# A decoder layer on one core: layer-norm passes and weight sums moved from VectorE to ScalarE, with a new order on every engine

## The chip, the cores and the metric

The kernel runs on one core of one Trainium2 chip. The metric is the device time of one execution in microseconds (us), the median of several runs. A core has a matmul engine (TensorE, PE in the profile), three elementwise engines (VectorE or DVE, ScalarE or ACT, GpSimd or POOL) and SyncE (SP), which here only issues DMAs. Each engine executes its own list of instructions strictly in order; between engines there are semaphores.

## The reference

x is 32 sequences of 64 rows of 256 numbers. The layer adds three things to x, one after the other, each computed from the layer norm of what there is so far:

```
x = x + self_attention(layernorm(x))        # 16 heads of 16, causal, softmax
x = x + cross_attention(layernorm(x), ctx)  # biases, key mask, scores clipped, result scaled and layer-normed
x = x + ffn(layernorm(x))                   # down(silu(a) * b), both products with quantised operands
layernorm(x) = (x - mean) / sqrt(var + 1e-5)
```

In the FFN each row of activations is rounded to 8 bits against its largest magnitude, and each weight matrix is rounded to -1, 0 or 1 times the mean of its magnitudes:

```
scale = clip(mean(abs(w)), 1e-5);  wq = clip(round(w / scale), -1, 1) * scale
```

So the sum of abs(w) over all weights must be known before the first FFN product.

## The kernel before, in words

The 2048 rows are 16 tiles of 128 rows (two sequences each). A tile n goes through some fifty small steps, each a function do_NAME(n). In the order of its data they are:

- stage A, self attention: statsA and mvA (mean and variance, VectorE), vepsA and rstdA (var + eps, its power of -0.5, GpSimd), xnA (normalise, VectorE, L1013), xn_t_A (transpose, PE), xnT_A (copy out of PSUM, ScalarE), q1, k1, v1 (PE), qT, kbd0, kbd1, v1_00 to v1_11 (ScalarE), scores (PE), negmax, sub0, sub1 (VectorE), expA0, expA1 (ScalarE), sumA, rsumA (VectorE), probN0, probN1 (GpSimd), p_t_0, p_t_1 (PE), pT0, pT1 (ScalarE), pvA (PE), oTA (ScalarE), yA (PE), x1 (residual, VectorE);
- stage B, cross attention: statsB, mvB, vepsB, rstdB, xnB (L1064), xn_t_B, xnT_B, q2, k2, v2 and their evacuations, stB (scores), expB, clip, pvB, rsumB, onB, o_t_B, oTB, yB, then yD, the statistics D, uD and x2;
- stage C, the FFN: the statistics C, xcC, amax and a few one-column operations, xr (the rounded activations, L1153), xq_t, xqT, up0, up1 (PE), tanh0, tanh1 (ScalarE), u0, h0, u1, h1, hmax0, hmax1, hs1 to hs4 (VectorE), hr, h_t, hT, down, fin, and the store.

Several tiles are under way at once: most buffers exist twice, xin six times, and the eight PSUM banks are handed out by tables (XT_A, QK_1 and so on), one entry a tile. The order of the work on each engine is a list of such calls, written out by hand for each engine (in `block.tensor`, `block.vector`, `block.scalar`, `block.gpsimd`, `block.sync`); nothing is scheduled at run time. A step waits on semaphores for its inputs; some waits stand between the calls, and guard a PSUM bank that is used again.

The weights of the FFN are summed once (weight_sum, L981, three pieces of 128x2048), the totals are brought together by two matmuls (L823, L824), and weight_scales, one rounding pass for each piece and `quantise` follow. PE's list also has hold_clock(n, bank): n matmuls of 128x128 whose result nobody reads (L677), put where PE would else stand idle.

Of the kernel before, what the change touches and what calls it, by code (L numbers as in the profile page):

```python
# [1372 lines left out]
```

## Time and profile before

| | us |
|---|---|
| median of 3 runs (296.78 to 298.64) | 298.39 |
| the profiled execution | 297.6 |
| its span, first to last instruction | 295.7 |
| PE busy, fillers included | 273.6 |
| VectorE busy | 258.8 |
| ScalarE busy | 213.4 |
| GpSimd busy | 125.7 |

Busy time is the union of an engine's instructions, so two that overlap count once, while the time of a group of instructions is the sum of their durations. A wait in the profile is idle time of an engine just before an instruction, put down to the event that released it. DMA matters at the start only: 7.6 of the 12.7 MB move in the first 45 us.

### The profile page before, as it was taken

How to read it: one execution, taken by the hardware profiler on the slowest of the kernel's cores; microseconds unless marked ns; L12 is line 12 of the kernel's file. 1: busy time of each engine (PE TensorE's matmuls, PEld its weight loads, DVE VectorE, ACT ScalarE, POOL GpSimd, SP SyncE). 2: the span in 40 equal slices, each digit the busy share in tenths (PEclk: the TensorE clock that was granted, in tenths of full speed). 3: DMA queues.
4: the chain of work that ended last, by engine and by line, in shares of the span. 5: the costliest groups of instructions: out<-in, count | busy, mean ns of one | idle time of the engine just before them, and what ended most of it. 6: DMA issues, size and time to landing. Idle time of an engine off the chain costs nothing.

```text
span 295.7 us, 9519 instructions
## 1 busy us (share of the span) xinstructions
PE 273.6 (93%) x3855; PEld 223.2 (75%) x3872; DVE 258.8 (88%) x696; ACT 213.4 (72%) x469; POOL 125.7 (43%) x215
## 2 busy tenths in 40 slices
PE   6988789999999999799999999899999999979785
PEld 6877577887888788597787788688787786567564
DVE  2569999999699799698998997898998999998991
ACT  2575569788678887786696889579786886655543
POOL 7222367466738225554343542532354624322100
PEclk9999999999999999999999999999999999979999
DMA  7980010001011001001000010000020000001001
GB/s 229 400 349 6 2 37 22 18 5 35 4 23 34 21 20 55 0 21 38 19 29 12 0 40 20 20 0 20 21 55 3 18 3 20 20 1 38 0 20 38
DMA packets 8683, 12.68 MB, mean 43 GB/s; under 512 B 1088, under 2 KB 7232, under 8 KB 8384
## 3 DMA queue, kind: packets, MB, share of 16 engines
q1 hardware_dynamic: 7344, 10.10, 10.3%
q10 hardware_dynamic: 1296, 1.98, 1.9%
q8 instruction: 31, 0.51, 0.7%
q14 instruction: 12, 0.10, 0.1%
HBM read 9.97 MB, written 2.10 MB: 41 GB/s over the span
## 4 chain that ended last, share of the span: by engine, by line
PE 39%; DVE 38%; ACT 10%; issue 5%; DMA 5%; ACTq 1%; POOL 1%; POOLq 0%; DVEq 0%
PE psum L617 12%; PE psum L623 8%; PE psum L629 5%; PE psum L671 3%; PE psum L645 3%; DMA ctx_sb<-in_ctxT 3%; DVE negmax L1018 3%; PE psum L663 3%; DVE wabs L981 2%; DVE hh L1163 2%; DMA xin<-in_xs 2%; DVE hh L1158 2%; DVE hh L1177 2%; DVE sumA L1033 2%; DVE x L1103 2%
## 5 line engine op out<-in xcount | busy, mean ns | idle before, releaser
L299 POOL TENSOR_TENSOR probN<-probA,rsumA 128x512 f32<-128x512 f32 x16 | 17.0, 1062 | 37.1 <-DVE rsumA L1038 37.1
L671 PE MATMUL psum<-wgu_q,xqT 128*128 128x512 bf16 x111 | 28.4, 379 | 3.5 <-issue 0.8
L536 ACT ACTIVATE hr<-hh,codedc,hsc 128x1024 f32<-128x1024 f32 x16 | 19.9, 1242 | 5.2 <-DVE hsc L1206 5.0
L1018 DVE TENSOR_REDUCE negmax<-psum 128x16 f32<-128x1024 f32 x16 | 19.4, 1215 | 3.8 <-PE psum L645 3.8
L677 PE MATMUL psum<-identb 128*128 128x128 bf16 x278 | 20.1, 239 | 2.5 <-POOL roundc L258 2.5
L327 POOL TENSOR_SCALAR probB<-expB,hi_all 128x1024 f32<-128x1024 f32 x16 | 18.1, 1128 | 10.1 <-ACT expB L509 10.0
L671 PEld LDWEIGHTS psum<-wgu_q,xqT 128*128 128x128 bf16 x128 | 11.5, 98 | 13.4 <-DVE hh L1177 0.9
L1033 DVE TENSOR_REDUCE sumA<-probA 128x16 f32<-128x1024 f32 x16 | 19.3, 1208 | 2.4 <-ACT probA L444 2.4
L677 PEld LDWEIGHTS psum<-identb 128*128 128x128 bf16 x278 | 19.1, 109 | 2.7 <-POOL roundc L258 2.4
L663 PEld LDWEIGHTS psum<-vB,probB 128*64 128x64 f32 x512 | 16.2, 138 | 6.5 <-DVE hh L1163 2.3
L332 POOL TENSOR_SCALAR vepsD<-mvD 128x1 f32<-128x1 f32 x16 | 5.8, 360 | 35.4 <-DVE mvD L1090 35.3
L663 PE MATMUL psum<-vB,probB 128*64 128x34 f32 x512 | 18.0, 225 | 2.5 <-DVE hh L1163 1.8
L541 ACT ACTIVATE hT<-psum 128x1024 bf16<-128x1024 int16 x16 | 16.4, 1023 | 4.9 <-PE psum L629 4.8
L322 POOL TENSOR_TENSOR x1b<-x,vectors_sb 128x256 f32<-128x256 f32 x16 | 11.8, 738 | 17.2 <-DVE x L1103 15.4
L629 PE MATMUL psum<-ident,probN 128*128 128x128 f32 x128 | 18.4, 277 | 0.5 <-ACT expB L509 0.5
L623 PE MATMUL psum<-xnTA,wq 128*128 128x128 f32 x128 | 17.6, 281 | 1.3 <-ACT xnTA L408 0.8
L623 PEld LDWEIGHTS psum<-xnTA,wq 128*128 128x128 f32 x128 | 15.8, 191 | 3.0 <-ACT xnTA L408 1.2
L509 ACT ACTIVATE expB<-psum 128x1024 f32<-128x1024 f32 x16 | 16.5, 1030 | 1.6 <-PE psum L645 1.4
L623 PE MATMUL psum<-ctx_sb,wk 128*128 128x128 f32 x128 | 17.3, 278 | 0.4 <-DMA ctx_sb<-in_ctxT 0.4
L617 PE MATMUL psum<-wdn_q,hT 128*128 128x256 bf16 x128 | 16.9, 275 | 0.8 <-ACT hT L541 0.8
L623 PE MATMUL psum<-xnTA,wk 128*128 128x128 f32 x128 | 17.6, 280 | 0.0
L623 PE MATMUL psum<-xnTB,wq 128*128 128x128 f32 x128 | 17.3, 278 | 0.0
(152 smaller groups left out, 842.5 us busy)
## 6 DMA issues: line engine op xcount, KB each, us to landing
xin<-in_xs SPq DMA_DIRECT2D x16, 128.0 KB, 2.9
wgu_f<-in_wgu SPq DMA_DIRECT2D x1, 2048.0 KB, 14.1
out<-fin SPq DMA_DIRECT2D x16, 128.0 KB, 1.7
ctx_sb<-in_ctxT SPq DMA_DIRECT2D x13, 128.0 KB, 2.2
wdn_f<-in_wdn SPq DMA_DIRECT2D x1, 1024.0 KB, 15.9
vectors_sb<-in_vectors ACTq DMA_DIRECT2D x1, 514.5 KB, 8.4
wv<-in_wv ACTq DMA_DIRECT2D x2, 256.0 KB, 5.5
wk<-in_wk SPq DMA_DIRECT2D x2, 256.0 KB, 5.0
```

Of the source, the lines that this page charges most:

```text
L299: pool.tensor_tensor(probN(n)[:, 0:8], exp_rows(n)[:, 0:8], rsumA(n)[:, 0:8].unsqueeze(2).broadcast_to([P, H // 2, S]), ALU.mult)\
L327: pool.tensor_scalar(probB(n)[:], expB(n)[:], hi_all[:, n:n + 1], E_LO, ALU.min, ALU.max)\
L509: act.activation(expB(n)[:], score_banks(SC_B[n]), ACT.Exp, scale=SCALE)\
L536: act.activation(hr(n)[:], hh(n)[:], ACT.Identity, bias=codedc[:], scale=hsc(n)[:, 2:3])\
L617: last = pe.matmul(dst, x[:, c, :], w[:, c, :], start=(c == 0), stop=(c == n - 1))
L623: last = pe.matmul(dst[:, o * P:(o + 1) * P], w[:, c, o * P:(o + 1) * P], x[:, c, :], start=(c == 0), stop=(c == CC - 1))
L629: last = pe.transpose(dst[:, c * P:(c + 1) * P], src[:, c * P:(c + 1) * P], idt[:])
L663: last = pe.matmul(bank(k)[h * S:(h + 1) * S, n * VW:(n + 1) * VW], prob[:, n % PC, (n // PC) * P + h * S:(n // PC) * P + (h + 1) * S], v[ ...
L671: last = pe.matmul(bank(k), x[:, c, :], wgu_q[:, c, f0:f0 + HALF], start=(c == 0), stop=(c == CC - 1))
L677: pe.matmul(bank(free, P), identb[:], identb[:], start=True, stop=True)
L1018: dve.tensor_reduce(negmax(n)[:].rearrange("p (r m) -> p r m", r=PC), score_rows(SC_A[n]), AX.X, ALU.max, negate=True)\
L1033: dve.tensor_reduce(sumA(n)[:], probA(n)[:].rearrange("p r (m k) -> p (r m) k", k=S), AX.X, ALU.add)\
```

## The change

Five things change.

1. xnA(n) and xnB(n) are done by ScalarE, as Identity(scale * x + bias) with scale = rstd and bias = shift. GpSimd gets a new one-column operation for each, do_shiftA and do_shiftB: shift = -mean * rstd.
2. The three sums of magnitudes are done by ScalarE, as Abs with a running sum (accum_out). The magnitudes themselves are written into wgu_q or wdn_q, which the quantisation overwrites later.
3. Several evacuations that had shared the wait or the signal of a neighbour have their own (kbd0, qT, v1_01, v1_10, qbd00 and others), so that they may stand in any order; PE waits for a few more semaphores.
4. The lists of calls of all five engines and the tables of PSUM banks are new.
5. The counts of filler matmuls differ: behind the first 64, before 13, 22, 75, 10, 34, 15, 30, 15, now 13, 74, 12, 41, 15, 16, 15.

The core of the diff (what is left out is the same kind of line, new semaphores and signals, and the lists of calls):

```diff
+            def do_shiftA(n):
+                pool.wait_ge(sems["rstdA"], n + 1)
+                pool.tensor_scalar(shiftA(n)[:], mvA(n)[:, 0:1], rstdA(n)[:], -1.0, ALU.mult, ALU.mult)\
+                    .then_inc(sems["shiftA"], 1)
...
+            def do_xnA(n):
+                act.wait_ge(sems["shiftA"], n + 1)
+                if n >= 2:
+                    act.wait_ge(sems["xn_t_A"], n - 1)
+                act.activation(xnA(n)[:], xin(n)[:], ACT.Identity, bias=shiftA(n)[:], scale=rstdA(n)[:])\
+                    .then_inc(sems["xnA_ready"], 1)
...
+            def do_xnB(n):
+                act.wait_ge(sems["shiftB"], n + 1)
+                act.activation(xnB(n)[:], x1(n)[:], ACT.Identity, bias=shiftB(n)[:], scale=rstdB(n)[:])\
+                    .then_inc(sems["xnB_ready"], 1)
...
+            act.activation(wgu_q[:, 1], wgu_f[:, 1], ACT.Abs, accum_out=wabs[:, 2:3]).then_inc(s_wsum, 1)
+            do_expA0(0); do_qT(2); do_kbd0(2); do_kbd1(2); do_expA1(1)
+            act.wait_ge(s_w["wdn"], 16)
+            act.activation(wdn_q[:], wdn_f[:], ACT.Abs, accum_out=wabs[:, 1:2]).then_inc(s_wsum, 1)
+            do_expA0(1); do_xnA(5); do_xnT_A(3)
+            act.wait_ge(s_w["wgu"], 16)
+            act.activation(wgu_q[:, 0], wgu_f[:, 0], ACT.Abs, accum_out=wabs[:, 0:1]).then_inc(s_wsum, 1)
...
             def do_scores(n):
+                pe.wait_ge(sems["kbd0_ready"], n + 1)
                 pe.wait_ge(sems["kbd1_ready"], n + 1)
+                pe.wait_ge(sems["qT_ready"], n + 1)
...
-            def do_xnA(n):
-                dve.wait_ge(sems["rstdA"], n + 1)
-                if n >= 2:
-                    dve.wait_ge(sems["xn_t_A"], n - 1)
-                dve.tensor_scalar(xnA(n)[:], xin(n)[:], mvA(n)[:, 0:1], rstdA(n)[:], ALU.subtract, ALU.mult)\
-                    .then_inc(sems["xnA_ready"], 1)
...
-            dve.wait_ge(s_w["wgu"], 16)
-            weight_sum(wgu_f[:, 1], AX.X, 2)
-            do_sumA(0); do_negmax(1); do_rsumA(0); do_sub0(1); do_sub1(1); do_xnA(5)
```

Three places show what the new lists do.

**ScalarE in the head.** probA is the exponentials of a tile (expA0, expA1), wabs the weight sums, probT pT0 and pT1, oTA the evacuated attention output. Before, the same stretch, from the first probT on:

```order
L449 ACTIVATE probT<-psum 128x512
L454 ACTIVATE probT<-psum 128x512
L459 ACTIVATE oTA<-psum 128x256
L426 ACTIVATE vA<-psum 64x8x16
L432 ACTIVATE vA<-psum 64x8x16
L429 ACTIVATE vA<-psum 64x8x16
L435 ACTIVATE vA<-psum 64x8x16
L440 ACTIVATE probA<-scA 128x512
L444 ACTIVATE probA<-scA 128x512
L408 ACTIVATE xnTA<-psum 128x256
```

Now, from the second tile's first exponentials on:

```order
L480 ACTIVATE probA<-scA 128x512
L605 ACTIVATE wdn_q,wabs<-wdn_f 128x2048
L475 ACTIVATE probA<-scA 128x512
L428 ACTIVATE xnA<-xin,shiftA,rstdA 128x256
L433 ACTIVATE xnTA<-psum 128x256
L608 ACTIVATE wgu_q,wabs<-wgu_f 128x2048
L490 ACTIVATE probT<-psum 128x512
...
L611 ACTIVATE wgu_f<-wgu_f,roundc,wrecip 128x2048
L495 ACTIVATE oTA<-psum 128x256
```

The sums of wdn and of the second gate piece stand between the exponentials of tile 1 and the first probT, and a 128x2048 rounding ahead of the first oTA; before, none of them was in ScalarE's list here.

**VectorE behind the last yB.** yD of tile 15 is the first step that reads it; hh_1 and hmax_1 are the MLP of tile 13. Before:

```order
L1080 SCALAR_TENSOR_TENSOR yD_1<-psum,rs_sb,bors 128x256
L1108 BN_STATS statsC_0<-x2_2 128x6
L1085 BN_STATS statsD_1<-yD_1 128x6
L1113 BN_AGGR mvC_0<-statsC_0 128x2
L1090 BN_AGGR mvD_1<-statsD_1 128x2
L1118 TENSOR_SCALAR xcC_0<-x2_2,mvC_0 128x256
L1095 SCALAR_TENSOR_TENSOR uD_1<-yD_1,mvD_1,vectors_sb 128x256
L1123 TENSOR_REDUCE amax_0<-xcC_0 128x1
L1158 SCALAR_TENSOR_TENSOR hh_1<-th_1,psum 128x512
L1163 TENSOR_TENSOR hh_1<-hh_1,psum 128x512
L1215 SCALAR_TENSOR_TENSOR fin_0<-psum,hsc_0,x2_0 128x256
L1168 TENSOR_REDUCE hmax_1<-hh_1 128x1
```

Now:

```order
L1133 SCALAR_TENSOR_TENSOR yD_1<-psum,rs_sb,bors 128x256
L1166 BN_AGGR mvC_0<-statsC_0 128x2
L1138 BN_STATS statsD_1<-yD_1 128x6
L1171 TENSOR_SCALAR xcC_0<-x2_2,mvC_0 128x256
L1143 BN_AGGR mvD_1<-statsD_1 128x2
L1176 TENSOR_REDUCE amax_0<-xcC_0 128x1
L1148 SCALAR_TENSOR_TENSOR uD_1<-yD_1,mvD_1,vectors_sb 128x256
L1182 TENSOR_SCALAR amax_0<-amax_0,rstdC_0 128x1
L1222 TENSOR_REDUCE hmax_1<-hh_1 128x1
L1192 TENSOR_SCALAR sx_0<-amax_0,wscale 128x1
L1156 SCALAR_TENSOR_TENSOR x2_0<-uD_1,rstdD_1,x1b_1 128x256
```

The 512-wide passes of tile 13 (L1158, L1163 and, further down, three more) stood behind yD_1; now only one, the reduction L1222, does.

**PE at the last yB** (L617 and L681 with wo,oTB). Before:

```order
L677 MATMUL psum<-identb 128x128 x22
L629 MATMUL psum<-ident,onB 128x128 x2
L617 MATMUL psum<-wdn_q,hT 128x256 x8
L617 MATMUL psum<-wo,oTB 128x256 x2
L629 MATMUL psum<-identb,xrC 128x128 x2
L629 MATMUL psum<-identb,hr 128x128 x8
L671 MATMUL psum<-wgu_q,xqT 128x512 x8
L617 MATMUL psum<-wdn_q,hT 128x256 x8
L677 MATMUL psum<-identb 128x128 x75
```

Now:

```order
L735 MATMUL psum<-wgu_q,xqT 128x512 x4
L693 MATMUL psum<-identb,hr 128x128 x8
L693 MATMUL psum<-ident,onB 128x128 x2
L681 MATMUL psum<-wdn_q,hT 128x256 x8
L681 MATMUL psum<-wo,oTB 128x256 x2
L741 MATMUL psum<-identb 128x128 x74
L693 MATMUL psum<-identb,xrC 128x128 x2
```

The products of tile 13 with the gate and up weights (L671, now L735) stood behind the last yB and stand ahead of it now, and 22 fillers are gone.

## Rows read from the trace of the kernel before

**Rows 1.** page, part 1: engine, busy us (share of the span), instructions

```profile
PE 273.6 (93%) x3855; PEld 223.2 (75%) x3872; DVE 258.8 (88%) x696; ACT 213.4 (72%) x469; POOL 125.7 (43%) x215
```

**Rows 2.** windows: stretch us, length, busy (x) per engine, PEclk, DMA share, GB/s

```profile
0.00:50.00 50.00, 42.62 (x593) 36.02 (x594) 38.75 (x72) 30.27 (x73) 24.63 (x53) 1.00 0.42 151
50.00:267.50 217.50, 208.80 (x2994) 169.72 (x3008) 198.81 (x561) 170.37 (x381) 98.49 (x156) 0.99 0.07 20
267.50:295.70 28.20, 22.21 (x272) 17.47 (x272) 21.26 (x65) 12.78 (x16) 2.61 (x6) 1.00 0.08 25
```

**Rows 3.** windows of line 677 alone, the filler matmuls, same columns

```profile
0.00:50.00 50.00, 5.67 (x64) 5.50 (x64) 1.00 0.42 151
50.00:267.50 217.50, 3.44 (x35) 3.20 (x35) 0.99 0.07 20
267.50:295.70 28.20, 10.97 (x179) 10.37 (x179) 1.00 0.08 25
```

**Rows 4.** waits of PE, 50 to 262 us: waiter, releaser, us, times, longest

```profile
PE psum L663 <- DVE hh L1163: 1.8, 1, 1.8
PE psum L645 <- DVE scA L1028: 1.3, 1, 1.3
...
PE psum L617 <- DVE hh L1163: 0.2, 1, 0.2
```

**Rows 5.** groups by line, VectorE: busy us, mean ns, idle before

```profile
L1013 DVE TENSOR_SCALAR xnA<-xin,mvA,rstdA 128x256 f32<-128x256 f32 x16 | 9.4, 590 | 2.8 <-POOL rstdA L294 2.8
L1064 DVE TENSOR_SCALAR xnB<-x,mvB,rstdB 128x256 f32<-128x256 f32 x16 | 8.4, 527 | 1.0 <-POOL rstdB L315 1.0
...
L981 DVE TENSOR_REDUCE wabs<-wgu_f 128x1 f32<-128x2048 f32 x2 | 4.6, 2278 | 0.0
```

**Rows 6.** tile xnA: ns min/median/max, first and last start

```profile
L1013 DVE TENSOR_SCALAR xnA<-xin,mvA,rstdA x16: 383/406/1191, 5.9 to 177.3; 128x256 f32<-128x256 f32 x16
```

**Rows 7.** groups by line, ScalarE, same columns as Rows 5

```profile
L536 ACT ACTIVATE hr<-hh,codedc,hsc 128x1024 f32<-128x1024 f32 x16 | 19.9, 1242 | 5.2 <-DVE hsc L1206 5.0
...
L473 ACT ACTIVATE qbd<-psum,bqm,head 128x128 f32<-128x128 f32 x16 | 7.3, 459 | 7.0 <-PE psum L623 6.6
...
L560 ACT ACTIVATE wdn_f<-wdn_f,roundc,wrecip 128x2048 f32<-128x2048 f32 x1 | 2.1, 2093 | 0.0
...
L398 ACT ACT_TABLE_LOAD x1 | 1.3, 1283 | 5.6 <-issue 5.6
```

**Rows 8.** timeline, ScalarE near 57 us: start us, us, engine, line

```profile
57.30 0.46 ACT L473 ACTIVATE qbd<-psum,bqm,head 128x128 f32<-128x128 f32 x1 [2.15 <-PE psum L623]
57.66 0.45 ACT L468 ACTIVATE qbd<-psum,bqm,head 128x128 f32<-128x128 f32 x1
```

**Rows 9.** groups by line, GpSimd, same columns as Rows 5

```profile
L310 POOL TENSOR_SCALAR vepsB<-mvB 128x1 f32<-128x1 f32 x16 | 4.0, 250 | 16.4 <-DVE mvB L1057 16.4
```

**Rows 10.** timeline, fillers, last yB, last xr, two MLP passes

```profile
262.80 2.55 PE L677 MATMUL psum<-identb 128*128 128x128 bf16 x22
...
266.63 1.03 PE L617 MATMUL psum<-wo,oTB 128*128 128x256 f32 x4
...
270.93 4.35 PE L677 MATMUL psum<-identb 128*128 128x128 bf16 x75
...
278.53 0.35 DVE L1153 TENSOR_SCALAR xrC<-xcC,sx 128x256 f32<-128x256 f32 x1
...
279.64 0.69 DVE L1163 TENSOR_TENSOR hh<-hh,psum 128x512 f32<-128x512 f32 x1
...
280.24 0.68 DVE L1172 SCALAR_TENSOR_TENSOR hh<-th,psum 128x512 f32<-128x512 f32 x1
```

**Rows 11.** groups by line, PE, same columns as Rows 5

```profile
L671 PE MATMUL psum<-wgu_q,xqT 128*128 128x512 bf16 x111 | 28.4, 379 | 3.5 <-issue 0.8 <-ACT xqT L520 0.7 <-DVE hh L1163 0.6
...
L617 PE MATMUL psum<-wdn_q,hT 128*128 128x256 bf16 x128 | 16.9, 275 | 0.8 <-ACT hT L541 0.8
...
L629 PE MATMUL psum<-identb,hr 128*128 128x128 bf16 x128 | 10.0, 222 | 0.9 <-ACT hr L536 0.6 <-DVE hh L1163 0.4
```

More of the change, by code:

```diff
@@ L113, in decoder_layer @@
         rstdA, rstdB, rstdC, rstdD = (ring("rstd" + s, [P, 1]) for s in "ABCD")
+        shiftA, shiftB = ring("shiftA", [P, 1]), ring("shiftB", [P, 1])
         xnTA, xnTB = ring("xnTA", [P, CC, P]), ring("xnTB", [P, CC, P])
@@ L467, in do_qbd00 @@
             def do_qbd00(n):
+                act.wait_ge(sems["q2_done"], n + 1)
                 act.activation(qbd(n)[:, 0, :, 0, :], bank(Q_2[n])[:, 0 * P:1 * P].rearrange("p (b q) -> p b q", b=NB),
-                                   ACT.Identity, bias=bqm[:, 0, 0:1], scale=head[:, 0:1])
+                                   ACT.Identity, bias=bqm[:, 0, 0:1], scale=head[:, 0:1])\
+                    .then_inc(sems["qbd00_ready"], 1)
             def do_qbd01(n):
@@ L473, in do_qbd01 @@
                 act.activation(qbd(n)[:, 0, :, 1, :], bank(Q_2[n])[:, 0 * P:1 * P].rearrange("p (b q) -> p b q", b=NB),
-                                   ACT.Identity, bias=bqm[:, 0, 1:2], scale=head[:, 1:2])
+                                   ACT.Identity, bias=bqm[:, 0, 1:2], scale=head[:, 1:2])\
+                    .then_inc(sems["qbd01_ready"], 1)
             def do_qbd10(n):
+                act.wait_ge(sems["q2_done"], n + 1)
                 act.activation(qbd(n)[:, 1, :, 0, :], bank(Q_2[n])[:, 1 * P:2 * P].rearrange("p (b q) -> p b q", b=NB),
@@ L481, in do_qbd11 @@
             def do_qbd11(n):
+                act.wait_ge(sems["q2_done"], n + 1)
                 act.activation(qbd(n)[:, 1, :, 1, :], bank(Q_2[n])[:, 1 * P:2 * P].rearrange("p (b q) -> p b q", b=NB),
-                                   ACT.Identity, bias=bqm[:, 1, 1:2], scale=head[:, 1:2])
+                                   ACT.Identity, bias=bqm[:, 1, 1:2], scale=head[:, 1:2])\
+                    .then_inc(sems["qbd11_ready"], 1)
             def do_kT0(n):
+                act.wait_ge(sems["k2_done"], n + 1)
                 act.activation(kT(n)[:, 0, :, :], bank(K_2[n])[:, 0 * P:1 * P].rearrange("p (b k) -> p b k", b=NB),
@@ L717, in do_pvA @@
             def do_pvA(n):
+                pe.wait_ge(sems["pT0_ready"], n + 1)
                 pe.wait_ge(sems["pT1_ready"], n + 1)
@@ L756, in do_stB @@
                 pe.wait_ge(sems["kT0_ready"], n + 1)
+                pe.wait_ge(sems["qbd01_ready"], n + 1)
+                pe.wait_ge(sems["qbd11_ready"], n + 1)
                 [scores(SC_B[n], kT(n), qbd(n), c, True) for c in range(CC)][-1]\
```

754 lines of the change are left out of this document (387 added, 367 removed).

## Prediction

> **What bounds the kernel now.** I read the page's busy shares first. PE stands at 93%, VectorE at 88%, ScalarE at 72%, GpSimd at 43% [rows 1]. PE's share holds filler: line 677 issues matmuls whose result nobody reads. I therefore cut the span at 50.0 and 267.5 us; at the second place the last output projection of the cross attention (yB of tile 15, 266.63 + 0.87) is done [rows 2, 3, 10]. Taking the fillers away, PE's real work is 42.62 - 5.67 = 36.95 us, 208.80 - 3.44 = 205.36 us and 22.21 - 10.97 = 11.24 us, together 253.55 us. The span of 295.7 us is that work plus four losses:
>
> - the first 7.9 us, before any activations are there;
> - 50.0 - 7.9 - 36.95 = 5.15 us in the rest of the head;
> - 217.5 - 205.36 = 12.14 us in the middle;
> - 28.2 - 11.24 = 16.96 us in the tail, the chain of the last tiles' MLP.
>
> So PE is the bound of the middle, but not a perfectly fed one, and the question is who starves it. In PE's own waits of the middle VectorE is the releaser eight times, 5.6 us in all, from 1.8 us down to 0.2 us [rows 4]. The fillers in the same stretch, another 3.44 us, stand where such a wait was foreseen; the 22 of them at 262.80 ran at 116 ns each against 58 ns for the 75 at 270.93, which is the lower of TensorE's two clock levels (1.2 against 2.4 GHz) after a stretch in which PE had waited for VectorE [rows 3, 4, 10]. That makes about 9.0 of the 12.1 us VectorE's doing. The chain through VectorE in the middle is the thing this change can shorten: 198.8 of 217.5 us there are busy on VectorE, 170.4 on ScalarE [rows 2].
>
> The profiled execution took 297.6 us, 1.9 us more than its span, and 0.8 us less than the median of the three runs. My sum is made against 295.7 + 1.9.
>
> **The change, part by part.**
>
> *VectorE loses* 16 xnA passes (9.4 us), 16 xnB passes (8.4 us) and three weight sums (3 x 2.28 = 6.8 us), 24.6 us in all [rows 5]. Uncontended an xnA takes 0.38 us and the worst took 1.19 us [rows 6]; at 0.38 each the relief is 12.2 + 6.8 = 19.0 us. I take 24.6 us, since the waiting with its neighbour goes as well. VectorE falls from 258.8 to 234.2 us, and in the middle, where about 24 of the 32 passes lie, by 24 x 0.56 = 13 us to 186 us.
>
> The spread from 0.38 to 1.19 us is a pass standing behind something. The Trainium skill, SBUF — State Buffer, section on who interferes with whom, says that VectorE in a two-port mode and GpSimd lock one port pair for a whole instruction. This case's 1.19 us pass agrees with it. By that rule GpSimd's short operations get shorter too; I add nothing for it.
>
> *ScalarE gains* 32 passes of 128x256 with a scale and a bias per partition. Such a pass takes 0.459 us for 128 elements and 1.242 us for 1024 [rows 7]; between them 256 elements come to 0.57 us. Two such neighbours start 0.36 us apart though each lasts 0.46 us, an overlap of 0.10 us [rows 8], so each new pass occupies the engine for 0.47 us: 32 x 0.47 = 15.0 us. The three sums read as many elements as the rounding of wdn_f, 2.09 us [rows 7]; none of the rows writes a running sum, so I bound one between 2.0 us and 2.4 us (a VectorE sum of the same size plus a little) and take 2.1 us. ScalarE goes to 213.4 + 15.0 + 6.3 = 234.7 us. In the middle it goes from 170.4 to 170.4 + 24 x 0.47 = 181.7 us, 84% of the stretch. A table load costs 1.28 us and there is one [rows 7]; the new order of ScalarE still holds one.
>
> *GpSimd gains* 32 one-column operations, shiftA and shiftB, at 0.25 us [rows 9]: 8 us on an engine that is 43% busy, but one more hop in the way from a tile's statistics to its transposes. With 0.57 against 0.41 us for the pass itself, each such way is about 0.4 us longer. It is hidden as long as the statistics are taken a tile ahead, as both orders do; without that cover it costs 32 x 0.4 = 13 us.
>
> *The head.* The bounds are a gain of 5.15 us (PE never idles) and a loss of 3 x 2.28 = 6.8 us (every sum becomes visible). In the new order of ScalarE the third sum stands ahead of the first probT, and the rounding of the gate weights ahead of the first oTA, where before it stood behind the second: 2.1 + 2.1 = 4.2 us exposed to PE. Against it stands the relief of VectorE, on which the softmax of the first tiles ran; half of its 6.8 us, 3.4 us, I count as visible. Net **+0.8 us**.
>
> *The middle.* Of VectorE's 9.0 us I expect half to go: its share of the stretch falls from 91% to 86%, ScalarE's rises from 78% to 84%, so some of the late VectorE results become late ScalarE results. Bounds: nothing gone, all 9.0 us gone. I take **-4.6 us**, leaving 7.5 us.
>
> *The tail.* The new PE order has up0 and up1 of tile 13, h_t and down of tile 12 ahead of the last yB. They move 28.4/16 + 10.0/16 + 16.9/16 = 3.5 us, and with the small xq_t 3.7 us, of PE work from the tail to the middle [rows 11]. Behind the last yB the new VectorE order has one 512-wide pass of tile 13 instead of six, at 0.60 us from start to start (279.64, 280.24), and neither fin of tile 12 nor the statistics of tile 14 [rows 10]: 3.0 + 0.7 (an estimate for the two, 0.35 us each, as the xr row) = 3.7 us less between the last yB, whose matmuls end at 267.5, and the xr of tile 15, which starts at 278.53 now. The tail becomes 24.5 us, the middle gets 3.7 us more work; net **0.0 us**. From xr of tile 15 on both orders hold the same twelve MLP passes. Bounds for the tail: -3.7 us if the moved work fills PE's idle time, +2 us if the fewer fillers (16 instead of 30 before the last h_t) leave PE at the lower clock.
>
> *Semaphores and the DMA queue.* The added waits on PE (kbd0_ready, qT_ready, pT0_ready, qbd01_ready, qbd11_ready) mostly name a neighbour of the event waited for already; I cost them at nothing, covered by those. SyncE's loads are re-ordered among themselves; nothing in the waits of PE names a load in the middle, so nothing is counted, and a late xin would show as a wait of statsA.
>
> **Sum:** 295.7 + 0.8 - 4.6 + 0.0 = 291.9 us of span, 293.8 us with the 1.9 us around it; against the median of 298.39 us that is -1.5%.
>
> **The rivals.**
>
> *No change.* PE's waits are set by what the order puts next to each other, not by how full VectorE is; the freed time only lengthens VectorE's idle time. For it: most of VectorE's waits on PE's path are single events, 1.8 and 1.3 us [rows 4], which a new order can recreate anywhere. Time: 295.7 + 0.8 + 1.9 = 298.4 us.
>
> *ScalarE becomes the bound (slower).* Place: the middle, where every evacuation that PE waits for (xnT, qT, kbd, probT, oT, qbd) queues behind new 0.47 us passes on an engine that runs in order. Price: if one of two passes reaches PE, 12 x 0.47 = 5.6 us, and nothing of VectorE's 9.0 us is won: 298.4 + 5.6 = 304.0 us. It decides from the point at which four in ten new waits of PE fall on a ScalarE result. Against it: 16% of ScalarE's middle stays free. The Trainium skill, ScalarE: Activation LUTs, rules for kernel authors, says to put additions and multiplications on VectorE, not ScalarE, as VectorE is faster per element. The trace agrees on the price, 0.38 against 0.57 us; by that rule the outcome is this rival.
>
> *VectorE was the whole cause.* All 9.0 us go: 295.7 + 0.8 - 9.0 + 1.9 = 289.4 us. For it: VectorE is 91% busy in the middle; against it: PE would be left with 3.1 us of idle time in 217 us.
>
> **How the numbers follow.** The forecast gets 0.45, no change 0.22, ScalarE as the bound 0.16, VectorE as the whole cause 0.17. The likeliest case's own range is 291 to 296.5 us. The range reaches into the fast case and half way to the slow one: 288 to 301 us, leaving out about 0.16. A difference of 1% (3 us) is about what a measurement of this kernel tells from none. Faster by more: 0.40 of the forecast and all of the fast case, 0.57. Within 1%: 0.04 of the forecast, 0.20 of no change and 0.01 of the slow case, 0.25. Slower: 0.15 and the rest of the others, 0.18.
>
> **What the new profile would show.** VectorE near 234 us and ScalarE near 235 us of busy time; xn passes of 0.57 us and sums of 2.1 us on ScalarE; GpSimd near 134 us. PE's time without fillers and work between 50 us and the end of the last yB near 7.5 us, with fewer and shorter waits for hh and scA. The last xr starting about 7.5 us behind the end of the last yB, not 11.0. The forecast is wrong if PE's waits name xnA, xnB, qT, kbd or probT for more than 6 us, if the first x1 comes later than now by over 3 us, or if that middle loss stays at 12 us.

## The result, and the profile after

The changed kernel takes 299.69 us (median of 11 runs, 297.62 to 302.90), the kernel before 297.1 us beside it (11 runs, 296.42 to 298.64). The ratio is 1.0079, with a 95% interval of 1.0051 to 1.0106: slower by 0.8%, where I had forecast 293.8 us. One of the 11 runs, the 302.90 us, lies in a slower state of the chip; such runs are left out of this and every other ratio. The profiled execution took 299.4 us for a span of 297.5 us. Its page, busy shares first, then busy tenths of PE, VectorE and ScalarE in 40 slices and the granted clock:

```profile
PE 274.6 (92%) x3826; PEld 222.2 (75%) x3844; DVE 240.5 (81%) x661; ACT 231.7 (78%) x507; POOL 132.5 (45%) x247
...
PE   6896876999999999999999999999999999998895
...
DVE  1456795459899979898898689999489998999992
ACT  1599966978997986898669969698947998884453
...
PEclk9999899999999999999999999999999999999999
```

The engines' loads came out nearly as worked out: VectorE 240.5 us (forecast 234.2), ScalarE 231.7 (234.7), GpSimd 132.5 (134) [rows 1]. VectorE lost 18.3 us, close to the 19.0 us of passes and sums without contention, where I had taken 24.6. The moved work on ScalarE, by line and form (count | busy us, mean ns):

```profile
L500 ACT ACTIVATE xnB<-x,shiftB,rstdB 128x256 f32<-128x256 f32 x16 | 9.6, 601 | 3.5 <-POOL shiftB L336 3.5
...
L428 ACT ACTIVATE xnA<-xin,shiftA,rstdA 128x256 f32<-128x256 f32 x16 | 9.4, 602 | 0.0
...
L602 ACT ACTIVATE wgu_q<-wgu_f 128x2048 bf16<-128x2048 f32 x1 | 1.9, 1916 | 0.0
...
L602 ACT ACTIVATION_READ_ACCUMULATOR wgu_q<-wgu_f 128x1 f32 x1 | 0.2, 207 | 0.0
```

A pass takes 0.60 us where I had 0.57, a sum 1.9 us with a read-out of its accumulator of 0.2 us behind it, 2.1 us as forecast. So the prices of the work were right and the time was not. Where PE lost it is in the slices: 6896876 at the start against nines later. PE's waits of the first 50 us (releaser: us in total, times, longest):

```profile
PE psum L681 <- ACT oTA L495: 4.1, 2, 3.3
PE psum L700 <- DVE scA L1086: 2.6, 1, 2.6
...
PE psum L693 <- DVE x L1107: 1.4, 1, 1.4
PE psum L681 <- DMA wv<-in_wv: 1.0, 1, 1.0
```

The same view of before has no wait for oTA:

```profile
PE psum L636 <- DVE scA L1028: 1.7, 2, 1.3
PE psum L655 <- ACT probT L454: 1.5, 2, 0.8
```

Cut at 60 us and at the end of the last yB, the windows are (span of the stretch, then busy time of each engine, with the granted clock behind):

```profile
0.00:60.00 60.00, 48.08 (x630) 41.09 (x638) 34.67 (x70) 44.39 (x100) 31.05 (x68) 0.97 0.35 129
60.00:274.14 214.14, 208.14 (x2975) 166.24 (x2977) 188.92 (x534) 177.33 (x396) 98.85 (x173) 1.00 0.07 21
274.14:297.50 23.36, 18.37 (x240) 14.92 (x238) 16.87 (x58) 9.98 (x12) 2.60 (x6) 1.00 0.07 24
```

Fillers (line 741) are 6.53, 1.06 and 10.47 us of it. That leaves 41.55 us of work done by 60 us. For the kernel before, PE alone, with fillers of 6.56, 2.55 and 10.97 us:

```profile
0.00:60.00 60.00, 52.22 (x708) 1.00 0.37 131
60.00:267.66 207.66, 199.36 (x2882) 0.99 0.07 20
267.66:295.70 28.04, 22.05 (x271) 1.00 0.08 25
```

By 60 us it has done 45.66 us of work. The changed kernel is 4.1 us behind there, and 1.8 us at the end of the span. These are two single executions. In other traces with the same order up to there, after's head had done 42.5 us of work by 60 us (the run with added VectorE passes below) and before's 44.6 us (the run with 96 repeated waits), so each side is known to about 1 us.

### The profile page after: what moved, and what is told of

The parts are those of the page before. It is cut to its first block, busy times and chain, and to the rows that moved or that the text cites. A ratio compares the mean times of both kernels' runs of the same rounds, so it can differ in the third digit from the quotient of the medians.

```text
span 297.5 us, 9567 instructions
## 1 busy us (share of the span) xinstructions
PE 274.6 (92%) x3826; PEld 222.2 (75%) x3844; DVE 240.5 (81%) x661; ACT 231.7 (78%) x507; POOL 132.5 (45%) x247
## 4 chain that ended last, share of the span: by engine, by line
PE 58%; ACT 17%; DVE 14%; issue 3%; POOL 3%; DMA 3%; ACTq 0%; POOLq 0%; DVEq 0%
PE psum L687 16%; PE psum L681 16%; PE psum L693 7%; PE psum L735 6%; PE psum L709 5%; PE psum L727 5%; DMA wv<-in_wv 3%; PE psum L719 2%; ACT hr L589 2%; PE psum L700 1%; ACT hT L594 1%; DVE negmax L1080 1%; ACT expB L562 1%; ACT probT L485 1%; DVE hh L1227 1%
## 5 line engine op out<-in xcount | busy, mean ns | idle before, releaser
L735 PE MATMUL psum<-wgu_q,xqT 128*128 128x512 bf16 x110 | 27.8, 379 | 2.3 <-ACT xqT L573 1.0
L314 POOL TENSOR_TENSOR probN<-probA,rsumA 128x512 f32<-128x512 f32 x16 | 16.7, 1042 | 17.6 <-DVE rsumA L1102 17.6
L308 POOL TENSOR_TENSOR probN<-probA,rsumA 128x512 f32<-128x512 f32 x16 | 17.7, 1106 | 12.2 <-DVE rsumA L1102 12.2
L693 PE MATMUL psum<-ident,probN 128*128 128x128 f32 x128 | 19.1, 280 | 2.0 <-DVE x L1107 1.4
L681 PE MATMUL psum<-wo,oTA 128*128 128x256 f32 x64 | 17.1, 390 | 4.1 <-ACT oTA L495 4.1
L735 PEld LDWEIGHTS psum<-wgu_q,xqT 128*128 128x128 bf16 x128 | 11.7, 98 | 11.7 <-ACT xqT L573 0.9
L741 PE MATMUL psum<-identb 128*128 128x128 bf16 x250 | 18.1, 240 | 2.5 <-POOL roundc L260 2.5
L741 PEld LDWEIGHTS psum<-identb 128*128 128x128 bf16 x250 | 17.2, 110 | 2.9 <-POOL roundc L260 2.5
L681 PE MATMUL psum<-wv,ctx_sb 128*128 128x256 f32 x64 | 17.1, 389 | 1.7 <-DMA wv<-in_wv 1.0
L681 PE MATMUL psum<-wdn_q,hT 128*128 128x256 bf16 x128 | 16.7, 273 | 2.1 <-ACT hT L594 1.9
L687 PE MATMUL psum<-xnTA,wq 128*128 128x128 f32 x128 | 18.4, 289 | 0.0
L693 PEld LDWEIGHTS psum<-ident,probN 128*128 128x128 f32 x128 | 14.5, 142 | 4.5 <-DVE x L1107 1.6
```

The source lines that it names most:

```text
L681: last = pe.matmul(dst, x[:, c, :], w[:, c, :], start=(c == 0), stop=(c == n - 1))
L687: last = pe.matmul(dst[:, o * P:(o + 1) * P], w[:, c, o * P:(o + 1) * P], x[:, c, :], start=(c == 0), stop=(c == CC - 1))
L693: last = pe.transpose(dst[:, c * P:(c + 1) * P], src[:, c * P:(c + 1) * P], idt[:])
L735: last = pe.matmul(bank(k), x[:, c, :], wgu_q[:, c, f0:f0 + HALF], start=(c == 0), stop=(c == CC - 1))
L741: pe.matmul(bank(free, P), identb[:], identb[:], start=True, stop=True)
```

## The experiments

Ratios are to the kernel before, run beside each. Differences between kernels in us are differences of ratios times 297 us; the intervals, of 0.4 to 1.3 us to each side, hold for each of the two kernels compared. "Clock" is the mean granted clock of TensorE over a run.

### The stall at 40 to 47 us

What stands there in after's trace, first VectorE, then GpSimd, then ScalarE (start, duration in us):

```profile
36.70 2.12 DVE L1063 TENSOR_SCALAR wgu_q<-wgu_f 128x2048 bf16<-128x2048 f32 x1
38.85 1.42 DVE L1064 TENSOR_SCALAR wgu_q<-wgu_q 128x2048 bf16<-128x2048 bf16 x1
40.19 0.41 DVE L1107 TENSOR_TENSOR x<-psum,xin 128x256 f32<-128x256 f32 x1
...
41.19 1.29 DVE L1063 TENSOR_SCALAR wdn_q<-wdn_f 128x2048 bf16<-128x2048 f32 x1
...
43.13 1.22 DVE L1063 TENSOR_SCALAR wgu_q<-wgu_f 128x2048 bf16<-128x2048 f32 x1
44.39 0.69 DVE L1064 TENSOR_SCALAR wgu_q<-wgu_q 128x2048 bf16<-128x2048 bf16 x1
```

```profile
36.69 1.04 POOL L314 TENSOR_TENSOR probN<-probA,rsumA 128x512 f32<-128x512 f32 x1 [3.06 <-DVE rsumA L1102]
37.69 2.02 POOL L308 TENSOR_TENSOR probN<-probA,rsumA 128x512 f32<-128x512 f32 x1
...
41.48 1.09 POOL L320 TENSOR_SCALAR vepsB<-mvB 128x1 f32<-128x1 f32 x1
42.65 1.74 POOL L325 TENSOR_TENSOR rstdB<-vepsB,nhalf 128x1 f32<-128x1 f32 x1
44.49 0.72 POOL L336 TENSOR_SCALAR shiftB<-mvB,rstdB 128x1 f32<-128x1 f32 x1
```

```profile
45.24 0.60 ACT L500 ACTIVATE xnB<-x,shiftB,rstdB 128x256 f32<-128x256 f32 x1 [2.24 <-POOL shiftB L336]
...
46.82 0.38 ACT L495 ACTIVATE oTA<-psum 128x256 f32<-128x256 f32 x1
```

VectorE quantises weights (wgu_q, wdn_q) from 36.7 to 45 us with only the first x of the attention between them. While it does, GpSimd's probN takes 2.02 instead of 1.04 us, vepsB 1.09, rstdB 1.74 and shiftB 0.72 us, and VectorE's own pass 2.12 instead of 1.22 us. ScalarE, in order, has reached xnB(0) and waits 2.24 us for shiftB; behind it stand three evacuations that are ready and oTA(2), for which PE waits 3.3 us. Two edits, each alone.

```diff
 ScalarE: do_pT1(2); do_v1_11(3);
-do_xnB(0);
 do_v1_00(3); do_v1_10(3); do_kbd1(3); do_oTA(2);
+do_xnB(0);
 do_qT(3);
```

> The changed kernel (after) with one row moved on ScalarE: xnB of tile 0 stands behind oTA of tile 2 instead of ahead of v1_00, v1_10, kbd1 of tile 3 and oTA(2). Theory A (the head is lost because ScalarE, which works in order, stands still for the shift of xnB(0), 2.2 us in its longest wait): PE's wait for oTA at about 47 us shrinks from 3.3 us to under 1 us, and the kernel comes about 1.5 to 2.5 us below after's 299.7 (297.2 to 298.2). Theory B (the slow GpSimd steps and VectorE's late x1 set the pace, and xnB(0) is only where it shows): the wait moves to xnB, x or xnT of tile 0 and the time stays within 0.7 us of after. Theory C (the head's loss is absorbed later in any case): same time, PE's work up to 60 us is higher but the end is not.

297.44 us, ratio 1.0006 (0.9985 to 1.0026): 2.2 us under after. The wait for oTA fell from 4.1 to 1.3 us in all, and one of 1.2 us for xnTA came up. Theory A holds for the time and for most of the wait.

```diff
 VectorE, between rsumA(2) and x1(1) (x1(0), statsB(0), mvB(0) stay)
-quantise(wgu 1) ... quantise(wdn); quantise(wgu 0)
 ...
 do_sumA(3); do_rsumA(3);
+quantise(wgu 1)
 do_rsumB(0); do_onB(0);
+quantise(wdn)
 do_negmax(4); ... do_uD(0);
+quantise(wgu 0)
```

> After with the three pairs of quantising passes moved on VectorE from between 36 and 44 us to the idle places at about 57, 61 and 65 us. Theory A' (those passes and GpSimd stretch each other; that makes x1(0), vepsB, rstdB and shiftB late): probN of tile 2, vepsB(0), rstdB(0) take their usual 1.04, 0.25 and 0.57 us instead of 2.02, 1.10 and 1.75; x1(0) starts at about 38 us instead of 40.2, PE stands about 3 us further at 50 us, and the time is 2 to 3.5 us under after (296.2 to 297.7). Rival: the head's loss comes from the weight sums ahead of the first softmax on ScalarE and the wait for scores of tile 2, all before 36 us: then x1(0) hardly moves, and the time stays within 1 us of after, or grows as the passes delay the softmax of tiles 3 and 4.

297.04 us, ratio 0.9997 (0.9978 to 1.0015): 2.4 us under after. GpSimd's timeline, the same steps:

```profile
34.30 1.04 POOL L314 TENSOR_TENSOR probN<-probA,rsumA 128x512 f32<-128x512 f32 x1 [2.26 <-DVE rsumA L1102]
35.30 1.04 POOL L308 TENSOR_TENSOR probN<-probA,rsumA 128x512 f32<-128x512 f32 x1
...
37.33 0.23 POOL L320 TENSOR_SCALAR vepsB<-mvB 128x1 f32<-128x1 f32 x1
37.64 0.57 POOL L325 TENSOR_TENSOR rstdB<-vepsB,nhalf 128x1 f32<-128x1 f32 x1
38.31 0.27 POOL L336 TENSOR_SCALAR shiftB<-mvB,rstdB 128x1 f32<-128x1 f32 x1
```

All have their short durations again. x1(0) starts at 36.0 instead of 40.2 us and shiftB is done at 38.6 instead of 45.2 us. Part of that is after's own execution: in the trace of the run with added VectorE passes, which has after's head, they stand at 37.8 and 42.8 us. From the start of x1(0) to the end of shiftB it is 5.0 us in both of these traces and 2.6 us here. PE's waits of the first 50 us:

```profile
PE psum L700 <- DVE scA L1086: 2.6, 1, 2.6
...
PE psum L681 <- ACT oTA L495: 1.9, 2, 1.0
```

The stretching is shown, since only the place of VectorE's passes was changed. It has moved with them and not gone: beside the passes at their new place an rstdA takes 1.22 us and an rstdD 1.56 us, and no long wait of PE follows. Both edits together:

> After with the two moves that helped alone: xnB(0) later on ScalarE, the quantising passes later on VectorE. If they cure one and the same stall (ScalarE waiting for xnB(0), itself late through the quantising passes), the gain is that of the larger one, 2.5 us, and the total is 296.7 to 297.5, as with either alone. If they were separate costs they add to some 4.5 us: 295.0 to 295.6.

296.25 us, ratio 0.9999 (0.9985 to 1.0013), within 0.2 us of either alone, where separate costs would have added to some 4.5 us. They cure one stall, worth about 2.4 us.

### The wait before the scores of tile 2, and the weight sums

PE waits 2.6 us for VectorE's sub0(1) at 27 us, and I first blamed a weight sum on ScalarE for it.

```diff
 VectorE: do_sub1(1);
-do_sumA(0); do_sub0(1);
+do_sub0(1); do_sumA(0);
```

> After with the first subtraction of tile 1 (sub0) ahead of the row sums of tile 0 on VectorE; the row sums wait for an exponential that stands behind a weight sum on ScalarE. Theory D: PE's 2.6 us wait before scores of tile 2 shrinks to about 1.3 us and the granted clock stays at 1.00 for the next q1 and k1 of tile 3 (3.3 us, about 1.5 us more than at the full clock), so PE is 2 to 3 us further at 35 us; total 0.5 to 2.5 us under after. Rival: the softmax of tile 0, which starts the chain to x1(0), becomes later by the 0.7 us of the subtraction, and the total does not change.

299.36 us, ratio 1.0068 (1.0035 to 1.0101), after's time. The wait fell to 1.5 us, and a new one of 1.5 us for probN took its place: the rival. With both edits above it gave:

> The three moves together. If the head term is where my sum missed (5 us of PE's idle time) and its parts add, PE's work up to 60 us reaches the 45.7 us of the kernel before and the total is 4 to 5.5 us under after, 294.2 to 295.7, near the forecast of 293.8. If the middle then gives the gain back (VectorE or ScalarE late there), the total is under 2 us below after.

297.37 us, ratio 1.0003 (0.9983 to 1.0023): the parts don't add. Then the sums were cut to one column each (the scales of the MLP weights are thereby left out).

> After with the three weight sums on ScalarE cut to one column each (the scales of the MLP's weights are left out but for that column), every wait and place kept. It prices the sums: if they stand in the way of the first softmaxes (theory S), the 6.3 us of ScalarE work that goes brings x1(0) from 40.2 to 36 or earlier, PE's 2.6 us wait for scA goes, and the total falls by 3 to 6 us (293.7 to 296.7). If the head is paced by the quantising passes and xnB(0) (theory A, A'), the total falls by less than 1.5 us, to 298.2 or more.

298.72 us, ratio 1.0071 (1.0049 to 1.0093), 0.2 us under after by the ratios, with intervals of 0.7 and 0.8 us to each side. In this order the 6.3 us of sums on ScalarE cost little over 1 us at most, and the 2.6 us wait stayed without them. VectorE and PE in this run:

```profile
21.80 1.22 DVE L1080 TENSOR_REDUCE negmax<-psum 128x16 f32<-128x1024 f32 x1 [1.51 <-PE psum L709]
23.06 0.69 DVE L1091 TENSOR_TENSOR scA<-psum,negmax 128x512 f32<-128x512 f32 x1
23.67 1.21 DVE L1097 TENSOR_REDUCE sumA<-probA 128x16 f32<-128x1024 f32 x1
24.79 0.68 DVE L1086 TENSOR_TENSOR scA<-psum,negmax 128x512 f32<-128x512 f32 x1
```

```profile
21.90 1.06 PE L687 MATMUL psum<-ctx_sb,wk 128*128 128x128 f32 x8
25.53 0.41 PE L700 MATMUL psum<-causal_q,identb 64*64 64x256 bf16 x8 [2.57 <-DVE scA L1086]
```

This is a chain: negmax, sub1, sumA(0), sub0, and only then the scores of tile 2, since in the new bank table the scores of tiles 1 and 2 lie in the same four PSUM banks, and the new PE list has just two short steps (21.6 to 23.0 us) between them. Two more edits on the kernel with two moves. Exponentials ahead of the sums:

```diff
 ScalarE: do_expA1(0);
+do_expA0(0);
 sum(wgu 1);
-do_expA0(0);
 (and the same with expA0(1) and sum(wdn))
```

> The two moves, and on ScalarE the exponentials expA0(0) and expA0(1) ahead of the weight sum that stood before each. The row sums of tile 0 then start about 2 us sooner and the subtraction of tile 1 behind them too: PE's 2.6 us wait for scA shrinks to under 1 us. Theory S gives 1.5 to 2.5 us under the kernel with the two moves (about 295). If the sum then delays qT(2) and kbd(2) instead, PE waits for these and the total stays within 0.7 us.

298.22 us, ratio 1.0073 (1.0048 to 1.0098): 2.2 us worse than without, and the wait still 2.6 us. Why it is worse I have not settled; in its profile the scores of tile 2 and the next projections ran at the lower clock. PE's own order:

```diff
 PE: do_k2(1);
+do_q1(3); do_k1(3);
 do_scores(2); do_p_t_1(0);
-do_q1(3); do_k1(3);
 (ScalarE: do_xnT_A(3) ahead of do_expA1(1))
```

> The two moves, and PE's q1 and k1 of tile 3 (2.0 us) ahead of the scores of tile 2 instead of behind them and p_t_1 of tile 0; for that ScalarE takes the evacuation xnT_A(3) in its idle time at 22 us, ahead of expA1(1). The wait of 2.6 us there was the same with and without the weight sums: it is the chain scores(1), negmax, sub1, sumA(0), sub0 on VectorE, because the scores of tiles 1 and 2 use the same PSUM banks. Theory F (PE time in the head is what counts): the wait becomes 0.5 us, the clock stays up, and the total falls by 1.5 to 2.5 us to 294 to 295. Rival G (the head is bound by the softmax chain of the first tiles, whatever PE does beside it): PE waits as much for probT, oTA or xnB afterwards, and the total stays within 0.5 us of the kernel with the two moves.

298.08 us, ratio 1.0048 (1.0034 to 1.0061), 1.5 us worse. The 2.6 us wait is gone, and PE waits in its place:

```profile
PE psum L693 <- ACT probT L490: 2.2, 1, 2.2
PE psum L687 <- ACT xnTA L433: 1.3, 1, 1.3
```

The waits move as rival G said: the softmax chain of the first tiles sets the pace there, and PE's order chooses at which step it stands. The time does not fit it, as G allowed 0.5 us; where the 1.5 us come from is not shown.

The sums back on VectorE, in after:

```diff
-ScalarE: three Abs activations with accum_out
+VectorE: three tensor_reduce, behind sub0(0), rsumA(0), sub1(2)
```

> After with the three weight sums back on VectorE, in its list where the kernel before had them (behind the subtractions of tiles 0, 1 and 2), all else as in after. If the sums on ScalarE are what made the head late (they stand ahead of the exponentials expA0(0), expA0(1) and of probT): x1(0) starts near the 35.9 us of before, PE's wait for scA at 27 us goes, total 2 to 4 us under after. If the head was lost by the quantising passes and xnB(0) alone: PE's wait for oTA at 47 us stays, x1(0) stays at 39 to 41 us as VectorE carries 6.8 us more, and the total is within 1 us of after or up to 2 us above.

300.89 us, ratio 1.0167 (1.0123 to 1.0211): 2.6 us worse than after, more than either reading allowed, with x1(0) at 41.9 us and PE's wait for oTA still 3.3 us. And the sums alone moved, in the kernel before (behind the exponentials of tiles 0, 1 and 2):

> The kernel before with only the three weight sums moved to ScalarE, behind the exponentials of tiles 0, 1 and 2; no other change of order. If a sum on ScalarE is as much in the way as one on VectorE: 297.1 within 1 us. If VectorE's relief in the head is worth the 3.4 us that I counted: 294 to 296. If ScalarE, which has the projections' evacuations to serve, delays PE by a sum each: up to 3 x 2.1 us, 299 to 303.

299.71 us, ratio 1.0116 (1.0076 to 1.0156), 3.4 us worse, with 3.5 us of waiting for probT and 2.7 us for xnTA. So the three sums cost next to nothing on ScalarE in the list written for them, and about a microsecond each on either engine when put into a list that was not. What they cost on VectorE in before's own list was not tested.

### The clock

```diff
 PE: do_k2(1);
+hold_clock(38)
 wait sub0(1); do_scores(2)
```

> After with 38 filler matmuls (2.2 us at 58 ns) ahead of PE's 2.6 us wait before the scores of tile 2. Theory E (the runs of after are slow partly because PE, idle there, then works at the lower of its two clock levels: granted clock 0.975 to 0.994 in its runs against 0.994 to 1.000 in most of before): the mean granted clock rises to 0.994 or more in nearly every run, and the median falls by 1 to 2 us (297.7 to 298.7). Rival: the lower clock only fills time in which PE would wait for oTA anyway; clock up, median within 0.5 us of after (299.2 to 300.2).

298.18 us, ratio 1.0051 (1.0030 to 1.0071), 0.8 us under after. (Its fillers write over the turned value bias, which is thereby left out of the result.) After's 11 runs had clocks of 0.975 to 0.994; of these 12, eleven had 0.994. The intervals of the two ratios overlap, so the 0.8 us are likely and not certain. With the two moves:

> The two moves and 38 filler matmuls ahead of the wait before the scores of tile 2 (in a bank that is free there, behind a wait for kbd1 of tile 2 that the scores have in any case). As the fillers alone took 0.8 to 1.5 us off after: 0.8 to 1.5 us under the kernel with the two moves, granted clock at 0.994 to 1.000. If the lower clock was only in the way of a PE that waits for oTA afterwards anyway: no difference, within 0.4 us.

296.20 us, ratio 0.9993 (0.9976 to 1.0009). Beside 0.9999 this is no difference that the runs can tell. So the lower clock was worth about 0.8 us on top of the stall, and without the stall nothing that the runs can tell.

### VectorE's relief in the middle

```diff
 VectorE, 23 times, when ScalarE makes xnA(6..15), xnB(3..15):
+tensor_scalar(spare, xin or x1, rs, 1.0, subtract, mult)
```

> After plus 23 idle passes on VectorE (128x256, a subtraction and a multiplication like the moved passes, result read by nobody), each at the moment at which ScalarE makes xnA (tiles 6 to 15) or xnB (tiles 3 to 15): VectorE carries its old load again, ScalarE keeps the new one, the order is after's. Theory of the prediction (VectorE's relief is what took 5 us of idle time out of the stretch from 50 us to the last yB): these 9 to 13 us bring it back, PE's waits name VectorE again, total 3 to 5 us over after (302.5 to 304.5). Rival (the new order of the engines did it; between 60 and 240 us both kernels left PE idle for 5.1 us): the total is within 1.5 us of after.

301.69 us, ratio 1.0165 (1.0128 to 1.0202), 2.6 us over after. From the first up-projection to the last yB it took 196.1 us; after took 193.4, and the other kernels with its order there 193.4 to 194.6. But the old load did not come back in full. The added passes, by line and form:

```profile
L1121 DVE TENSOR_SCALAR wgu_f<-xin,rs_sb 128x256 f32<-128x256 f32 x10 | 3.4, 355 | 0.0
L1124 DVE TENSOR_SCALAR wdn_f<-x,rs_sb 128x256 f32<-128x256 f32 x8 | 3.2, 401 | 0.0
```

With five more of 0.35 us they are 8.5 us of passes, and VectorE's busy time rose by 5.5 us (240.5 to 246.0); at the 0.56 us that a moved pass took in before [rows 5], 23 are 12.9 us. PE waits for the softmax's subtraction again:

```profile
PE psum L681 <- DVE scA L1091: 1.3, 1, 1.3
```

The relief is real, about 2.6 us for two thirds of the load that left the middle. Scaled up by 12.9 over 8.5 it would be 3.9 us, an estimate, beside the 4.6 us that I had.

### The change without its new order

Each pass moved to the place that ScalarE's list had reached when VectorE made it, shift on GpSimd, all else as before:

> The kernel before with only the 32 normalising passes moved from VectorE to ScalarE (with the shift on GpSimd), each where ScalarE stood in its list when VectorE made the pass; no other order changed. If VectorE's relief is worth what the test with added passes on VectorE said (2.2 to 2.6 us for 23 of them), and ScalarE has the room: 293.5 to 296 against 297. If a pass in a list that was not written for it holds up the evacuations behind it (the longer way over the shift, 0.4 us a time): 298 to 303. I take the second for a little likelier, since the list of after needed other banks and another order everywhere.

298.54 us, ratio 1.0076 (1.0048 to 1.0104), 2.3 us slower than before, in the second of the two ranges. PE's waits between 50 and 262 us:

```profile
PE psum L658 <- ACT expB L538: 1.2, 1, 1.2
PE psum L665 <- ACT vA L464: 1.1, 1, 1.1
PE psum L658 <- ACT hr L565: 1.1, 2, 0.8
PE psum L665 <- ACT expB L538: 1.0, 1, 1.0
```

The releasers are now mostly steps of ScalarE, where before they were VectorE's [rows 4]. With the sums too:

> The kernel before with both moves of work, the passes and the three sums, on ScalarE, and the order of before: the change without its new order. The sums alone cost 3.4 us there. If the parts add: the time with the passes alone plus 2 to 3.5 us. If the passes relieve the softmax that the sums delayed: plus 1 us or less.

304.22 us, ratio 1.0241 (1.0214 to 1.0269): 4.9 us more than with the passes alone, outside both readings, and more than the 2.3 and 3.4 us of the two parts together. The move of work alone costs 7.2 us; the new order, with its bank tables, fillers and waits, takes 4.8 us of that back.

### Waits that are met

After has 96 more waits on PE. They had stood in my sum at nothing. 192 repeated ones on top of the kernel with two moves:

> The kernel with the two moves (296.3 us), and 192 more waits on PE that ask again for a semaphore that the step has waited for anyway (4 in each scores and stB, 2 in each pvA and up1), so that none of them ever holds anything up. Theory W (PE's list in after holds 96 more waits than before's, and a wait that is met still costs PE its 20 to 30 ns, which the trace books as busy time of the matmuls around it): +3.8 to 5.8 us, 300 to 302. Rival (the sequencer runs ahead of the array, and a met wait costs nothing): within 0.5 us, 295.8 to 296.8.

296.62 us, ratio 0.9979 (0.9959 to 0.9998). 96 repeated ones in the kernel before:

> The kernel before with 96 such repeated waits on PE, in the steps and in the numbers in which after has more than before (2 in each scores and stB, 1 in each pvA and up1). Theory W: +1.9 to 2.9 us, 298.7 to 299.8. Rival: within 0.5 us of before.

296.30 us, ratio 0.9966 (0.9940 to 0.9992). And 96 taken out of the kernel with moves and fillers:

> The two moves and the fillers (296.2 us), with 96 of PE's waits taken out: of the three in scores and in stB and of the two in pvA only the one is kept whose step comes last in ScalarE's list, of up0 and up1 of a tile only the earlier one waits. The order is as safe as before, since ScalarE works in order. Theory W: -1.9 to -2.9 us, 293.3 to 294.3, at the forecast of 293.8 and under both kernels. Rival: within 0.5 us, 295.7 to 296.7.

296.64 us, ratio 0.9984 (0.9962 to 1.0006). Theory W is out: it wanted at least +3.8, +1.9 and -1.9 us, and the runs are 0.6, 1.0 and 0.3 us under the kernels that they were made from. That term of the sum was right. That waits which hold nothing up came out 1.0 us faster also shows how far single differences under 1 us can be trusted. No kernel here is over 0.4% faster than before.

## Why the prediction was wrong, by its own steps

The forecast was that the relief of VectorE outweighs a late softmax in the head. It failed in two steps: the head, where the quantising passes around x1(0) stood in no term, and the middle, where PE's idle time was taken for time that can be saved. Against the profiled execution of before the forecast was +0.8 (head), -4.6 (middle) and 0.0 (tail), -3.8 us. The traces give +1.8. I take the lengths of the stretches, corrected by the work that lies in them: 3.6 us of PE work moved from the tail to ahead of the last yB (11.69 and 8.13 us of tail work in two traces with all records; forecast 3.7). My head was cut at 50 us; here it ends at 60 us.

- **Head: +4.1 instead of +0.8**, within the bounds of -5.15 and +6.8. This step failed by 3.3 us, of which up to 2 us can be the two executions: after's first matmul that is no filler starts 0.9 us later than before's (8.8 against 8.0 us), and that start varies from 7.8 to 8.9 us over the traces, whatever the kernel. I had priced the sums and the rounding in ScalarE's list, and the sums turned out to cost next to nothing (0.2 us, give or take 1). The term that was missing, put at nothing without a reason, is the place of the quantising passes in VectorE's new list: after has them from 36.7 us on, around the first x1, and before from 46.3 us on. There too a vepsA takes 1.20 us and an rstdA 1.83 us beside VectorE's long passes, but they belong to tiles further ahead, and PE has no wait for oTA. The stall that it makes costs 2.4 us, by two experiments. About 0.8 us is the lower clock. I had written that the longer way over shiftB is hidden as long as the statistics are taken a tile ahead; for tile 0 there is no tile ahead.
- **Middle: -1.2 instead of -4.6**: 214.14 - 207.66 = 6.5 us longer, less 3.6 moved and 4.1 not yet done at 60 us. This step failed by 3.4 us, although the number that I had asked for came true: PE's time without work between 50 us and the end of the last yB fell from 12.1 to 7.1 us (forecast 7.5). In the kernel with moves and fillers, which is level with before at 60 us, the windows are:

```profile
0.00:60.00 60.00, 53.34 (x766) 1.00 0.35 129
60.00:270.84 210.84, 205.54 (x2887) 1.00 0.07 21
270.84:294.20 23.36, 18.60 (x241) 1.00 0.07 24
```

With fillers of 7.78, 1.06 and 10.47 us, the middle has 205.54 - 1.06 = 204.5 us of work in 210.8 us; before has 199.36 - 2.55 = 196.8 in 207.7. Time without work fell by 4.5 us, and the time booked as work rose by 7.7, of which 3.6 were moved. The stretch became 0.5 us cheaper. Two things are mixed in it. First, the ledger of before lacked records. Of 128 matmuls of the gate and up products 111 are there [rows 11], and what was lost I had counted as idle (the 0.8 us put down to "issue" there are such holes). The same row of the kernel with the passes alone moved, which keeps before's order on PE:

```profile
L700 PE MATMUL psum<-wgu_q,xqT 128*128 128x512 bf16 x128 | 32.3, 380 | 1.3 <-ACT xqT L549 0.5 <-DVE fin L1230 0.4 <-DVE hh L1192 0.2
```

With all records and the clock at 1.00 that kernel has 255.8 us of work, and the kernel before with 96 repeated waits, also complete and at 1.00, has 255.1 us, where I had 253.55. In the latter PE's time without work from 50 us to the last yB is 8.8 us and not 12.1; with two moves and fillers it is 6.4 us. So the idle time fell by 2.4 us where my ledger shows 5. Second, the new order has 258.2 us for the same 3594 matmuls, also complete and at the full clock. Started one behind the other, the matmuls of a group overlap in the trace; within the groups both orders take the same (185.5 us before, 185.4 now). All of the difference lies in the first matmul of each of the 357 groups, 70.9 us of added busy time before and 74.0 now (other pairs of complete traces give 71.2 to 71.4 and 73.8 to 74.2). Part of it are starts that come late by less than the overlap of 0.07 to 0.16 us, which the trace books as work and not as waiting: 63 of them and 5.9 us, where before's order has 50 and 4.6 us. It is not the added waits. The rest, and which results these starts wait for, stays open.
- **Tail: -1.1 instead of 0.0.** 23.36 us against 28.04, forecast 24.5, with 3.6 us less work in it. The mechanism was right, fewer of VectorE's passes stand ahead of the last xr; it was 1.1 us better.
- **Prices of the moved work, GpSimd's load, added waits, the queue of loads:** right, or too small to matter. VectorE's relief alone measured 2.6 us with two thirds of the load, which does not contradict my 4.6 us; that the new order or the longer way over ScalarE gave part of it back is argued from the sums above and not shown.

Together +4.1 - 1.2 - 1.1 = +1.8 us; the medians differ by 2.6. That ScalarE's and GpSimd's busy times came out as forecast says nothing for the steps that failed.

Of the rivals, "no change" has the number of the kernel once its head is cured (296.2 us, ratio 0.9993) but only half its mechanism: the new order did recreate waits, and yet VectorE's relief was worth time. "ScalarE becomes the bound" (304.0 us) did not happen in after, where ScalarE's waits in the middle stay under 0.8 us each; it did in the kernel with before's order, 304.2 us. The closeness of the two numbers is chance, as 3.4 us of it are the sums in the head, but its mechanism, evacuations held up in ScalarE's list, is what that run's waits name. My mark for a wrong forecast, the first x1 later by over 3 us, was met in after's trace: 40.2 against 35.9 us. In the trace with added VectorE passes, which has the same head, it is 37.8 us, so the mark was met partly by chance.

The Trainium skill, SBUF — State Buffer, section on who interferes with whom, says that VectorE in a two-port mode and GpSimd shut each other out of a port pair for a whole instruction. The trace agrees, at 2.12 instead of 1.22 us for a quantising pass and 1.74 instead of 0.57 us for rstdB. The ends show it best: vepsB, rstdB and shiftB end at 42.57, 44.39 and 45.21 us, each 0.04 to 0.13 us behind the end of the VectorE pass that it stood beside (42.48, 44.35, 45.08). By that rule the place of long VectorE passes matters to GpSimd's short ones; in the prediction I used it only to explain the passes that went away, and did not look for those that moved into the way.

## What to carry to other kernels

When a change comes with a new order, look in every engine's list at what now stands around the first tile's critical steps, long set-up passes above all: here 7 us of weight quantising around x1(0) cost more than the three sums on which the eye was. Make the ledger of a bound engine by the length of a stretch for the same instructions, and count its records first; busy time is a union of overlapping, modelled durations, and idle time saved in it need not be time saved. Take two traces of each kernel before reading 1 us out of one: here the same head differed by 0.9 us of work at 60 us. Price a moved operation with the order that it will run in: the same move was 7.2 us slower than before in the old order, and 2.3 us in the new one.

## What the runs showed of the hardware

- Short GpSimd steps beside VectorE's 128x2048 quantising passes: vepsB 1.09 instead of 0.23 us, rstdB 1.74 instead of 0.57, shiftB 0.72 instead of 0.27, probN 2.02 instead of 1.04.
- A ScalarE activation that accumulates over 128x2048 takes 1.9 us, and a read of the accumulator of 0.18 to 0.21 us is issued behind it.
- A met wait on PE costs nothing measurable: with 192 more of them the ratio to before is 0.9979, beside 0.9999 without.
- Between 25 and 30 us, after PE had stood 2.6 us, the granted clock of after was 0.88, partly at 1.2 GHz; 38 fillers in that wait kept the mean clock of nearly all runs at 0.994. The stall does not always lower it at once: in the trace with added VectorE passes, after the same 2.6 us, it was 1.00 between 25 and 30 us, and 0.66 between 45 and 50 us, behind the wait for oTA.
- Where a group of matmuls started late by less than the 0.16 us by which matmuls overlap in the trace, the delay showed as busy time of PE and as no wait: 5.9 us in the kernel with two moves and fillers, 4.6 us in before's order.
